# Two PSUM banks for the local blocks' scores, one shared bank for turned queries and keys

## The diff under test

The scores of the two heads of a pair (queries and keys of one on partitions 0 to 63, of the other on 64 to 127) go to two banks, each half filled, at the same output partitions. Before, the four outputs 32 partitions high in one bank were two pairs' heads. The pair now picks the output partitions and the head picks the bank, so the order of heads in the score tile changes, and with it the order in which `wvo` is laid out. The eighth bank's place is made by letting the turned queries and the turned keys use one bank after each other: TensorE turns the queries earlier in the step, ScalarE copies them out ahead of the exponentials, and TensorE turns the keys where it did before, once the queries are copied.

```diff
--- before.py
+++ after.py
@@ -288,7 +288,7 @@
 
     LAG_TR, LAG_S, LAG_PN, LAG_AV = 1, 2, 3, 4
     N_STEPS = STEPS + 7
-    PJ, TQ, TK, SB, VP, PO, FB = ps[:, 0:2, :], ps[:, 2, :], ps[:, 3, :], ps[:, 4, :], ps[:, 5, :], ps[:, 6, :], ps[:, 7, :]
+    PJ, TQK, SB, VP, PO, FB = ps[:, 0:2, :], ps[:, 2, :], ps[:, 3:5, 0:TB * KEYS], ps[:, 5, :], ps[:, 6, :], ps[:, 7, :]
     FF_WIDE, FF_ROW, FF_VAR = FB[:, 0:3 * P].rearrange("p (j c) -> p j c", j=3), FB[:, 3 * P:4 * P], FB[:, 0:P]
     FF_LOADS_A_LAYER = 3
     LN_HALVES = norm_halves(ps, (0, 1, 2, 3))
@@ -468,20 +468,18 @@
                 t, up = divmod(m % (2 * TB), 2)
                 if m == 0:
                     pe.wait_ge(tables_done.sem, tables_done.at(1))
-                    pe.matmul(SB.rearrange("p (i c) -> p i c", i=2), core.ident16[:, :], band[:, None, :].to_broadcast([P, 2, TB * KEYS]),
-                              start=True, stop=False, skip_group_check=True)
+                    for e in range(2):
+                        pe.matmul(SB[:, e, :], core.ident16[:, :], band[:, :], start=True, stop=False, skip_group_check=True)
                 else:
                     pe.wait_ge(band_set.sem, band_set.at(m))
                 pe.wait_ge(q_kept.sem, q_kept.at(m + 1))
                 pe.wait_ge(k_kept.sem, k_kept.at(m + 1))
-                for i in range(2):
-                    for w in range(TB):
-                        for j in range(4):
-                            p, e = divmod(j, 2)
+                for w in range(TB):
+                    for pair in range(4):
+                        for e in range(2):
                             rows = slice(64 * e, 64 * e + 64)
-                            at = (i * TB + w) * KEYS
-                            last = pe.matmul(SB[32 * j:32 * j + 32, at:at + KEYS], qt[rows, m % 2, (2 * i + p) * TB + w, :],
-                                             kt[rows, 4 * up + 2 * i + p, t * P + w * WIN:t * P + w * WIN + KEYS], start=False, stop=i == 1 and w == TB - 1, skip_group_check=True)
+                            last = pe.matmul(SB[32 * pair:32 * pair + 32, e, w * KEYS:w * KEYS + KEYS], qt[rows, m % 2, pair * TB + w, :],
+                                             kt[rows, 4 * up + pair, t * P + w * WIN:t * P + w * WIN + KEYS], start=False, stop=w == TB - 1, skip_group_check=True)
                 last.then_inc(s_ready.sem, 1)
             if (n := ff_tile(k, 6)) is not None:
                 if n == 0:
@@ -518,6 +516,13 @@
                 for j, rows in enumerate(FF_ROWS):
                     last = pe.matmul(FF_WIDE[0:rows, j, :], w1[:, l % 2, FF_AT[j]:FF_AT[j] + rows], fh[:, :], start=True, stop=True)
                 last.then_inc(value_ready.sem, 1)
+            m = item(k, LAG_TR)
+            if m is not None:
+                pe.wait_ge(qkr_done.sem, qkr_done.at(m + 1))
+                pe.wait_ge(k_kept.sem, k_kept.at(m))
+                for j in range(4):
+                    last = pe.transpose(TQK[:, j * P:j * P + P], qkr[:, m % 2, 0, j * P:j * P + P], core.ident[:, :])
+                last.then_inc(tq_ready.sem, 1)
             m = item(k, 0)
             if m is not None:
                 values(2 * m + 1)
@@ -537,14 +542,9 @@
                 last.then_inc(gate_ready.sem, 1)
             m = item(k, LAG_TR)
             if m is not None:
-                pe.wait_ge(qkr_done.sem, qkr_done.at(m + 1))
-                pe.wait_ge(q_kept.sem, q_kept.at(m))
+                pe.wait_ge(q_kept.sem, q_kept.at(m + 1))
                 for j in range(4):
-                    last = pe.transpose(TQ[:, j * P:j * P + P], qkr[:, m % 2, 0, j * P:j * P + P], core.ident[:, :])
-                last.then_inc(tq_ready.sem, 1)
-                pe.wait_ge(k_kept.sem, k_kept.at(m))
-                for j in range(4):
-                    last = pe.transpose(TK[:, j * P:j * P + P], qkr[:, m % 2, 1, j * P:j * P + P], core.ident[:, :])
+                    last = pe.transpose(TQK[:, j * P:j * P + P], qkr[:, m % 2, 1, j * P:j * P + P], core.ident[:, :])
                 last.then_inc(tk_ready.sem, 1)
             if (n := ff_tile(k, 5)) is not None:
                 l = n // TB
@@ -613,13 +613,18 @@
                 act.activation(fq[:, :], FF_VAR, ACT.Ln, bias=core.small[:, EPS_COL:EPS_COL + 1]).then_inc(fln_done.sem, 1)
                 act.wait_ge(fln_done.sem, fln_done.at(n + 1))
                 act.activation(fq[:, :], fq[:, :], ACT.Exp, scale=-0.5).then_inc(frs_done.sem, 1)
+            m = item(k, LAG_TR)
+            if m is not None:
+                act.wait_ge(tq_ready.sem, tq_ready.at(m + 1))
+                act.activation(qt[:, m % 2, :, :].rearrange("p w c -> p (w c)"), TQK, ACT.Copy).then_inc(q_kept.sem, 1)
             m = item(k, LAG_S)
             if m is not None:
                 act.wait_ge(max_done.sem, max_done.at(m + 1))
                 if m >= 2:
                     act.wait_ge(pn_done.sem, pn_done.at(m - 1))
                 for i in range(8):
-                    last = act.activation(pr[:, m % 2, i, :], SB[:, i * KEYS:i * KEYS + KEYS], ACT.Exp, bias=neg[:, m % 2, i:i + 1])
+                    e, w = divmod(i, TB)
+                    last = act.activation(pr[:, m % 2, i, :], SB[:, e, w * KEYS:w * KEYS + KEYS], ACT.Exp, bias=neg[:, m % 2, i:i + 1])
                 last.then_inc(exp_done.sem, 1)
             if (n := ff_tile(k, 5)) is not None:
                 act.wait_ge(av_ready.sem, av_ready.at(2 * n + 2))
@@ -627,14 +632,10 @@
                     act.wait_ge(zt_ready.sem, zt_ready.at(n))
                 act.activation(zt[:, :], PO[:, tile_cols(n)], ACT.Copy).then_inc(z_kept.sem, 1)
             before = item(k, LAG_S)
-            m = item(k, LAG_TR)
-            if m is not None:
-                act.wait_ge(tq_ready.sem, tq_ready.at(m + 1))
-                act.activation(qt[:, m % 2, :, :].rearrange("p w c -> p (w c)"), TQ, ACT.Copy).then_inc(q_kept.sem, 1)
             if before is not None and before + 1 < STEPS:
                 kind = 0 if (before + 1) % (2 * TB) < 2 else 1
                 act.wait_ge(exp_done.sem, exp_done.at(before + 1))
-                act.activation(SB.rearrange("p (i c) -> p i c", i=2), bandf[:, kind, None, :].to_broadcast([P, 2, TB * KEYS]), ACT.Copy).then_inc(band_set.sem, 1)
+                act.activation(SB, bandf[:, kind, None, :].to_broadcast([P, 2, TB * KEYS]), ACT.Copy).then_inc(band_set.sem, 1)
             m = item(k, 0)
             if m is not None:
                 act.wait_ge(ssc_done.sem, ssc_done.at(m + 1))
@@ -666,7 +667,7 @@
             m = item(k, LAG_S)
             if m is not None:
                 dve.wait_ge(s_ready.sem, s_ready.at(m + 1))
-                dve.tensor_reduce(neg[:, m % 2, :], SB.rearrange("p (n c) -> p n c", c=KEYS), AX.X, ALU.max, negate=True).then_inc(max_done.sem, 1)
+                dve.tensor_reduce(neg[:, m % 2, :].rearrange("p (e w) -> p e w", e=2), SB.rearrange("p e (w c) -> p e w c", c=KEYS), AX.X, ALU.max, negate=True).then_inc(max_done.sem, 1)
             m = item(k, LAG_PN)
             if m is not None:
                 dve.wait_ge(den_done.sem, den_done.at(m + 1))
@@ -713,7 +714,7 @@
             if m is not None:
                 dve.wait_ge(tk_ready.sem, tk_ready.at(m + 1))
                 t, up = divmod(m % (2 * TB), 2)
-                dve.tensor_copy(kt[:, 4 * up:4 * up + 4, WIN + t * P:WIN + t * P + P], TK.rearrange("p (k c) -> p k c", k=4)).then_inc(k_kept.sem, 1)
+                dve.tensor_copy(kt[:, 4 * up:4 * up + 4, WIN + t * P:WIN + t * P + P], TQK.rearrange("p (k c) -> p k c", k=4)).then_inc(k_kept.sem, 1)
             m = item(k, 0)
             if m is not None:
                 dve.wait_ge(ss_done.sem, ss_done.at(m + 1))
@@ -918,7 +919,8 @@
         wv = [pt[:, 2 + l, 0:INNER] for l in range(DEPTH)]
         wo = [pt[:, 2 + l, INNER:2 * INNER].rearrange("p (k c) -> p k c", c=P) for l in range(DEPTH)]
 
-        wvo = [pt[:, l, :].rearrange("p (j c) -> p j c", j=4) for l in range(DEPTH)]
+        wvo = [pt[:, l, :].rearrange("p (j u e c) -> p u j e c", j=4, u=2, e=2) for l in range(DEPTH)]
+        of_stack = lambda l, pairs, e: wvo[l][:, :, pairs, e, :]
         wvt = [out[:, 2 * i:2 * i + 2, :].rearrange("p g (k c) -> p (g k) c", c=P) for i in range(2)]
     tmp = raw
     mean = pt[:, 1, 0:2 * SH].rearrange("p (s h) -> p s h", s=2)
@@ -1192,11 +1194,12 @@
                 if l:
                     kept = made_act if what == LOWER else made_dve
                     pe.wait_ge(kept.sem, kept.at(l))
-                for c in range(what - LOWER, 8, 2):
-                    for e in range(2):
-                        u, j = divmod(2 * c + e, 4)
-                        rows = slice(64 * e, 64 * e + 64)
-                        last = pe.matmul(ps[:, 2 + j, u * P:u * P + P], wvt[l % 2][rows, c, :], wo[l][rows, c, :], start=True, stop=True)
+                for up in range(2):
+                    for pair in (0, 1) if what == LOWER else (2, 3):
```

(12 more changed lines are left out.)

## The program it belongs to

```python
DIM, DEPTH, HEADS, DIM_HEAD, WINDOW = 128, 6, 16, 64, 32
def local_attention(q, k, v):                 # each window of 32 sees itself and the one before
    ...
    sim = jnp.einsum('bhwie,bhwje->bhwij', bq, bk2) * QK_SCALE
    sim = jnp.where(mask, -jnp.finfo(sim.dtype).max, sim)
    attn = jax.nn.softmax(sim, -1)
    out = jnp.einsum('bhwij,bhwje->bhwie', attn, bv2)
def attn_layer(x, Wqkv, qs, ksc, Wo):
    q, k, v = jnp.split(x @ Wqkv, 3, -1)
    q, k = l2norm(q) * qs, l2norm(k) * ksc    # per head, then rotary tables on both
    ...
    return out @ Wo
def ffn_layer(x, g, bln, W1, b1, W2, b2):
    xn = (x - mu) / jnp.sqrt(var + 1e-05) * g + bln
    a, gate = jnp.split(xn @ W1 + b1, 2, -1)
    return a * jax.nn.gelu(gate, approximate=False) @ W2 + b2
for i in range(DEPTH):
    x = attn_layer(shift_tokens(x), Wqkv[i], q_scale[i], k_scale[i], Wo[i]) + x
    x = ffn_layer(shift_tokens(x), ln_g[i], ln_b[i], W1[i], b1[i], W2[i], b2[i]) + x
```

## Baseline

| | |
|---|---|
| time, median of 3 runs | 1370.02 us (1368.86 to 1382.3) |
| profiled execution, span of the slowest core | 1372.3 us |
| spans of the 8 cores in it | 1362.9 to 1372.3 us |
| mean granted TensorE clock, dies 0 and 1 | 0.881, 0.881 |
| TensorE busy (matmul / weight load) | 1132.9 us (83%) / 649.3 us (47%) |
| VectorE, ScalarE, GpSimd busy | 906.7 us (66%), 860.4 us (63%), 548.1 us (40%) |
| score matmuls (L483) | 6144 records, 105.4 us busy |
| exponentials (L622) | 768 records, 166.7 us busy |
| copy of the turned queries (L633) | 96 records, 59.3 us busy |
| chain that ended last, by engine | TensorE 58%, VectorE 11%, ScalarE 10% |

### Profiler output for the unedited kernel

One profiled execution on the slowest core, in us unless ns is written; L12 is line 12 of the kernel. 1 busy time (PEld: TensorE's weight loads), 2 busy tenths in 40 slices (PEclk: granted clock), 3 DMA queues, 4 the chain that ended last, 5 costly groups with the idle time before them and its releaser, 6 DMA issues.

```text
span 1372.3 us, 35117 instructions; the slowest of 8 cores (1362.9 to 1372.3 us)
## 1 busy us (share of the span) xinstructions
PE 1132.9 (83%) x14519; PEld 649.3 (47%) x14519; DVE 906.7 (66%) x1611; ACT 860.4 (63%) x2162; POOL 548.1 (40%) x369
## 2 busy tenths in 40 slices
PE   5467789999999899976249799999999999967577
PEld 3412135555656555654124255656555555643234
DVE  1365159888888888862234498888888888735241
ACT  2304647888888788873106378888888878743314
POOL 1000046656556755640000275656565665420010
PEclk8855979999999999995557799999999999968658
DMA  7633021011110100000241201010101010010010
GB/s 204 231 92 79 1 77 63 3 49 32 30 51 24 63 18 2 2 2 1 92 85 40 77 9 57 18 63 18 63 18 63 3 28 2 2 33 0 27 43 5
DMA packets 54059, 60.80 MB, mean 44 GB/s; under 512 B 29904, under 2 KB 45996, under 8 KB 49340
## 3 DMA queue, kind: packets, MB, share of 16 engines
q1 hardware_dynamic: 53036, 52.26, 12.7%
q10 hardware_dynamic: 864, 6.29, 1.3%
HBM read 49.83 MB, written 8.59 MB: 43 GB/s over the span
## 4 chain that ended last, share of the span: by engine, by line
PE 58%; DVE 11%; ACT 10%; SPq 9%; issue 9%; DMA 3%; ACTq 0%; DVEq 0%
PE ps L437 9%; PE ps L464 7%; PE ps L512 4%; PE ps L483 4%; PE ps L527 3%; PE ps L543 3%; PE ps L547 3%; PE ps L536 3%; ACT L596 3%; SPq L374 3%; PE ps L519 3%; PE ps L1130 2%; PE ps L1168 2%; ACT gl L602 2%; PE ps L496 2%
## 5 line engine op out<-in xcount | busy, mean ns | idle before, releaser
L412 POOL TENSOR_TENSOR ra<-ra,rb 128x1024 f32<-128x1024 f32 x96 | 227.0, 2364 | 130.7 <-DVE rb L691 130.6
L417 POOL TENSOR_TENSOR qkr<-ra,inv 128x1024 f32<-128x1024 f32 x96 | 182.6, 1902 | 176.9 <-ACT inv L646 174.9
L437 PE MATMUL ps<-wvo,z 128*32 128x512 f32 x1536 | 210.8, 611 | 8.6 <-ACT vs L572 8.5
L464 PE MATMUL ps<-wq,z 128*128 128x512 f32 x384 | 186.5, 609 | 4.0 <-issue 4.0
L622 ACT ACTIVATE pr<-ps,neg 128x64 f32<-128x64 f32 x768 | 166.7, 329 | 0.6
L572 ACT ACTIVATE vs<-ps 128x512 f32<-128x512 f32 x192 | 112.8, 588 | 36.7 <-PE ps L437 36.1
L1372 DVE TENSOR_REDUCE nm<-ps 128x1 f32<-128x512 f32 (+3 forms) x128 | 69.2, 586 | 90.1 <-PE ps L1108 89.6
L425 POOL TENSOR_TENSOR pn<-pr,rden 128x512 f32<-128x512 f32 x96 | 100.1, 1043 | 67.5 <-DVE rden L675 67.5
L483 PEld LDWEIGHTS ps<-kt,qt 64*32 64x32 f32 x6144 | 89.9, 107 | 73.4 <-issue 69.5
L688 DVE TENSOR_TENSOR ra<-ps,rope 128x1024 f32<-128x1024 f32 x96 | 113.2, 1179 | 15.1 <-ACT sq L593 15.1
L593 ACT ACTIVATE sq<-ps 128x1024 f32<-128x1024 f32 x96 | 98.3, 1024 | 33.6 <-PE ps L464 32.7
(11 more groups left out here) (288 smaller groups left out, 2034.9 us busy)
## 6 DMA issues: line engine op xcount, KB each, us to landing
wvo<-wvo_scratch SPq DMA_DIRECT2D x12, 1024.0 KB, 5.4
wq<-in_L_ffn_Wqkv SPq DMA_DIRECT2D x12, 1024.0 KB, 5.3
wvo_scratch<-pt ACTq DMA_DIRECT2D x6, 1024.0 KB, 11.1
w<-in_L_ffn_W SPq DMA_DIRECT2D x12, 341.0 KB
pt<-in_L_ffn_Wqkv SPq DMA_DIRECT2D x6, 512.0 KB, 9.1
pt<-in_L_ffn_Wo SPq DMA_DIRECT2D x6, 512.0 KB, 9.9
w<-in_L_ffn_W SPq DMA_DIRECT2D x12, 128.0 KB
ks<-norm_pieces SPq DMA_DIRECT2D x2, 576.0 KB
```

The lines of the kernel that those rows point to most:

```text
L412: pool.tensor_tensor(ra[:, m % 2, :, :], ra[:, m % 2, :, :], rb[:, :, :], ALU.add).then_inc(sum_done.sem, 1)
L417: pool.tensor_tensor(qkr[:, m % 2, :, :].rearrange("p s (h c) -> p (s h) c", c=HD), ra[:, m % 2, :, :].rearrange("p s (h c) -> p (s h) c", ...
L437: last = pe.matmul(VP[32 * j:32 * j + 32, :], z[:, w * WIN:w * WIN + WIN], wvo[l % 2][:, j, :], start=True, stop=True)
L464: last = pe.matmul(PJ[:, qk, :], z[:, tile_cols(n)], wq[l % 2][:, at:at + 512], start=True, stop=True)
```

## Measured

Slower: a run takes 1.8% more time than it did.

| | before | changed |
|---|---|---|
| time, median | 1374.44 us (4 runs, 1368.86 to 1382.3) | 1398.43 us (4 runs, 1395.27 to 1401.97) |
| ratio, 95% interval | | 1.0182 (1.0135 to 1.0228) |
| spans of the 8 cores, profiled | 1362.9 to 1372.3 us | 1386.3 to 1394.9 us |
| first square to last square of both local blocks, mean of the cores | 822.3 us | 846.8 us |
| all the rest of the span, mean of the cores | 543.9 us | 542.9 us |

A forecast was written before the change was run, and what follows sets the result against it. TensorE's chain of waits was taken to bound the tile-normalising step, the gelu wait the other. Later zt less faster scores, 48 x (0.6 - 0.43), with small corrections, gave roughly +6 us: 1376 us, range 1358 to 1396.

The forecast's parts named there:

- the odd step pays for the query copy on ScalarE: Local blocks, step normalising a finished tile: query copy ahead of the exponentials ends zt about 0.6 us later; TensorE waits.
- `zt` is the only delay in the odd step: Same step: only the later zt, 0.6 us, was counted as delaying TensorE; the shared bank was to cost no wait.
- faster scores give 0.43 us a tile: TensorE's scores, 1.03 us for 64 passes, fall to 0.6 us with eight places; counts on the path once a tile.
- the streaming part: The part of the 1.03 us score group read as limited by four places in flight; eight should halve it.
- The prediction's sum: Both local blocks: 48 x (0.6 - 0.43) = +8 us, slightly less for woven-in preparation, plus about 1 us for copies: roughly +6 us.
- The second copy of the weight products: First stage: splitting the weight-product copies adds at most 2 us, entered in the sum as about 1 us.
- The prediction's rival for the slow side: Scores limited by issue of 128 instructions, nothing pays for later zt: 48 x 0.6 us, 1399 us; over 1% slower given 0.24.

## Review

### Why the kernel got slower, and where the prediction was wrong

The prediction said 1376 us, range 1358 to 1396 us, same time within 1%; it added 6 us to 1370.02 us, the kernel before in three runs, which with a fourth is 1374.44 us. Measured were 1398.43 us, a ratio of 1.0182 (1.0135 to 1.0228). A tile takes two steps, an even one and an odd one, in which the feed-forward's gelu runs and `zt`, the copy of the attention's output, is made. The main cause of the outcome is the new order of the turned queries, not the two banks: with that order alone put into the kernel before, it takes 1415.21 us, ratio 1.0272. Its two delays in the odd step are worth about 0.45 us in three tiles of four, 16 us of the 24.5 us; with both taken out of the changed kernel the odd step is again 9.11 us and the time 1377.28 us, ratio 1.0024 (1.0 to 1.0049). In each layer two of the four tiles are typical, one has the bias matmuls in addition and one VectorE's tables for the next layer. The tile with the bias matmuls came out 0.67 us shorter in that run than in the kernel before; without this side gain, some 8 us, the return would have been less complete.

1. **That the odd step pays for the query copy on ScalarE: the mechanism was right, the size too large.** The copy moved ahead of the exponentials, `zt` ends later, and its transpose on TensorE waits for it, 11.8 us in 22 waits on the slowest core, against none before. The odd step grew from 9.11 to 9.56 us, 0.45 us where 0.6 us was forecast. It grew so in 36 tiles and not in 48: where VectorE makes the next layer's tables, TensorE waits for VectorE anyway.

2. **That `zt` is the only delay in the odd step: wrong, though it did not change the size.** The early query transposes also push the feed-forward's output product back on TensorE, VectorE's read of it ends later, and the transpose of `zt` needs that bank. With `zt` copied first, the odd step was still 9.51 us; with the queries turned in TensorE's wait for the gelu alone, 9.56 us; with both, 9.11 us. Before, three chains (ScalarE's `zt`, VectorE's output, TensorE's own key transposes) ended within 0.15 us of each other, and the change delayed two of them alike.

3. **That faster scores give 0.43 us a tile: the size was wrong, 0.24 us measured.** The scores went from 1.03 to 0.79 us, and only in the even step do they count, as forecast. The prediction took the streaming part as wholly limited by places and halved it. With the new layout but four places at a time, the scores took 0.92 us, so eight places as such are worth only about 0.13 us. The Trainium skill, "TensorEngine Tiling (Array Packing)", section "Gotcha 1: PSUM Pressure", has different row tiles write to different banks, and not into one bank at the same time. The kernel before put both row halves into one bank, in turn, and took 1.03 us; 0.92 us with a bank for each points the same way, but the order of the halves changed with it, so no run here shows that rule by itself.

4. **The prediction's sum has no term for the moved query transposes on TensorE, and this is the step that failed most.** They are the same transposes, but in the even step they now stand between two groups of 32-column matmuls that stood side by side. The same work takes 3.79 us and not 3.51 us. With the queries turned right behind the full-width variance matmul, and nothing else moved, the even step went from 8.23 to 7.94 us. So their place costs 0.28 to 0.29 us a tile, 13 to 14 us in all, and eats the whole gain of the scores: the even step went from 8.18 to 8.23 us, where the forecast had it 0.43 us shorter.

5. **The clock was left out.** Inside the blocks TensorE's granted clock was at half for 5.3 stretches of 3.4 us a core in the changed kernel and 0.9 before. In the stretch below, from a tile in which VectorE makes the next layer's tables, the mean granted clock is 0.51, that is 1.2 GHz instead of 2.4, right behind an odd step in which TensorE paused for 1.25 us and again for 0.47 us, and the projections took 3.64 us instead of 1.88 us (columns: us, busy us and count of each engine, granted clock, DMA share, GB/s):

```profile
541.20:543.00 1.80, 1.38 (x10) 1.14 (x10) 1.75 (x4) 1.04 (x4) 1.62 (x1) 1.00 0.00 0
543.19:546.60 3.41, 3.41 (x5) 1.06 (x4) 2.28 (x6) 0.90 (x3) 1.76 (x1) 0.51 0.00 0
546.76:550.00 3.24, 3.24 (x101) 2.07 (x104) 2.32 (x4) 2.17 (x5) 1.04 (x1) 1.00 0.02 5
```

The Trainium skill, "TensorE: Matmul & The Clock Gate", section "What's actually happening", says that the engine's clock is gated by how busy it has been of late. The traces agree as far as they go. TensorE idles for 0.44 us in a typical odd step before and 1.18 us in the changed kernel, and the stretches grew from 0.9 to 5.3. With the queries turned in its wait for the gelu alone, it idles for 1.00 us, of which 0.94 us are one piece; there are 11.9 stretches, and the time is 1412.78 us with even and odd steps of the changed kernel in three tiles of four. The fourth, with the tables, carries most of the difference: in the mean of the cores it takes 20.3 us against 19.5 us in the changed kernel, twelve times over, and the blocks are 9.8 us longer.

The sum closes. In a typical tile +0.45 (odd step) + 0.28 (place of the transposes) - 0.24 (scores) = +0.49 us, and 0.50 us was measured. Two of four tiles show 0.50 us and the one with the bias matmuls 0.54 us; the one with the tables shows 0.04 us where it has no half clock in it. That is 1.58 us a layer, 19 us for twelve layers. With 4.4 more stretches at the half clock of about 1.45 us each, 6 us, it makes 25 us of the 24.5 us measured. The prediction had +0.17 us for all 48 tiles. The second copy of the weight products, forecast at 1 to 2 us, is not resolved: the blocks begin at 181.2 us instead of 180.2 us, but in the other runs at 180.0 to 183.7 us, and latest in the kernel that has no second copy.

The prediction's rival for the slow side gave 1399 us, next to the measured 1398.43 us. That is luck: it stood for scores that gain nothing and 0.6 us lost in all 48 tiles; measured were scores 0.24 us shorter, 0.45 us lost in 36 tiles, the transposes' place and the clock.

What stays open is why the new layout makes the scores 0.1 us shorter even with four places at a time, why the copy of `zt` ahead of the exponentials makes the tile with the bias matmuls shorter than before, and what exactly makes the clock fall in one tile and not in the next of the same make. That it follows the pauses was seen in these runs; it was not set by an experiment of its own. No run joins the two cures, the transposes behind the variance in even steps and ahead of the value product in odd ones with `zt` first. An even step of 7.94 us and an odd one of 9.11 us would make a typical tile 0.24 us shorter than before; that is an estimate from two different runs.

### What to carry to other kernels

To make room for a faster group, work is often moved: price the move, not only the group. Ask at its new place what stands on either side of it (here, full-width transposes between 32-column groups, 0.28 us), and which copies and which banks' releases it pushes back on every engine, above all where several chains end within 0.2 us of each other; taking out one of them alone then shows next to nothing in a typical tile (9.56 to 9.51 us here). Find a place where the engine waits anyway: in the odd step the wait for the gelu took the transposes for nothing. And look at every kind of tile: with the queries turned ahead alone, medians of 8.23 and 9.56 us hid one kind in four that was 1.5 us longer.

### What the runs showed of the hardware

- 64 score passes (64 rows by 32 columns, 64 columns streamed) take 1.03 us in four places of one bank with the row halves in turn, 0.92 us in two banks with one row half after the other, and 0.79 us in two banks and eight places. Doubling the places in the same layout took off 14% (0.92 to 0.79 us), far from half.
- Four full-width transposes take 0.44 us among full-width work, and standing between two 32-column groups they cost 0.28 us more (3.79 against 3.51 us for the same groups).
- Single pauses of TensorE of at most 1.8 us, in steps of 8 to 12 us, went with stretches of 3.4 us at the half clock. They grew from 5.3 to 11.9 a core when the pause before `zt` in a typical tile went from 0.54 to 0.94 us, and each cost about 1.5 us: 20.58 us for a tile with half clock in it, 19.06 us for one of the same kind without.
